# A selective-scan layer with routed experts: GpSimd adds two products per group of four states, TensorE sums three terms

**Trace summary.** How to read it: one execution, slowest core, us unless ns; L and a number is a source line. 1 busy time by engine, 2 the same in 40 slices (tenths; PEclk the granted TensorE clock), 3 DMA queues, 4 the chain that set the end, 5 groups by cost and what they waited for, 6 DMA issues and landing times.

```text
span 770.5 us, 12211 instructions
## 1 busy us (share of the span) xinstructions
PE 646.3 (84%) x3704; PEld 483.5 (63%) x3704; DVE 653.5 (85%) x1062; ACT 359.9 (47%) x638; POOL 466.8 (61%) x252
## 2 busy tenths in 40 slices
PE   2679989988898869968998599869987887788994
PEld 1256666765676546746676467646774665487994
DVE  5088799799979988999899898999799999776663
ACT  1654564472447234644455344734473322264662
POOL 1263595757576748566757664857585765144553
PEclk9879999998899979997999799979988899999998
DMA  4320211031302220212021100402040232325330
GB/s 157 127 107 0 112 69 69 1 116 65 96 1 111 69 97 0 111 68 95 0 111 68 70 27 28 151 20 76 2 163 8 89 138 90 116 61 148 93 98 19
DMA packets 24943, 58.70 MB, mean 76 GB/s; under 512 B 3118, under 2 KB 17458, under 8 KB 20800
## 3 DMA queue, kind: packets, MB, share of 16 engines
q1 hardware_dynamic: 21376, 50.39, 19.1%
q0 software_dynamic: 3088, 7.39, 2.7%
q10 hardware_dynamic: 432, 0.40, 0.2%
HBM read 49.46 MB, written 9.22 MB: 76 GB/s over the span
## 4 chain that ended last, share of the span: by engine, by line
DVE 36%; PE 34%; issue 16%; ACT 5%; POOL 3%; DMA 3%; DVEq 1%; SPq 0%; ACTq 0%; POOLq 0%
PE dv L531 10%; DVE dv L962 10%; PE bank L408 7%; DVE prod L981 7%; PE ysum L547 5%; PE dv L644 4%; PE ysum L658 4%; DVE row L1012 3%; DVE dt L951 3%; DVE k_pool L962 3%; DVE cand L1033 3%; ACT a_bar L785 2%; PE bank L418 2%; DMA pack<-pack_d 1%; POOL rows_d L1378 1%
## 5 line engine op out<-in xcount | busy, mean ns | idle before, releaser
L531 PEld LDWEIGHTS dv<-big,xcT 128*128 128x128 f32 x2048 | 274.5, 207 | 146.3 <-DVE prod L981 99.2
L531 PE MATMUL dv<-big,xcT 128*128 128x129 f32 (+1 forms) x2048 | 297.6, 297 | 70.8 <-DVE prod L981 70.6
L962 DVE TENSOR_TENSOR_SCAN dv<-dv,a_bar 128x512 f32<-128x512 f32 x192 | 232.2, 1221 | 21.3 <-PE dv L531 15.4
L785 ACT ACTIVATE a_bar<-dt,neg_a 128x512 f32<-128x512 f32 x256 | 169.0, 713 | 169.5 <-DVE dt L951 94.3
L1348 POOL TENSOR_TENSOR prod<-k_pool,big 128x1024 f32<-128x1024 f32 x32 | 76.3, 2386 | 117.9 <-DVE k_pool L962 114.0
L981 DVE SCALAR_TENSOR_TENSOR prod<-dv,inv_a,big 128x512 f32<-128x512 f32 x192 | 139.9, 729 | 1.0 <-POOL prod L1359 1.0
L1338 POOL TENSOR_TENSOR big<-pack,bc_T 128x2064 f32<-128x2064 f32 x32 | 119.9, 3760 | 30.5 <-DVE bc_T L926 30.5
L1359 POOL TENSOR_TENSOR prod<-prod 128x1024 f32<-128x1024 f32 x31 | 73.3, 2364 | 29.8 <-DVE prod L981 29.6
L962 DVE TENSOR_TENSOR_SCAN k_pool<-dv,a_bar 128x512 f32<-128x512 f32 x64 | 77.9, 1218 | 14.6 <-PE dv L531 14.5
L1353 POOL TENSOR_TENSOR prod<-prod 128x1024 f32<-128x1024 f32 x31 | 78.9, 2547 | 0.0
L408 PE MATMUL bank<-xn_pad,pack 128*128 128x512 f32 x128 | 59.9, 612 | 5.3 <-ACT xn_pad L702 5.3
(11 more groups left out here) (173 smaller groups left out, 812.5 us busy)
## 6 DMA issues: line engine op xcount, KB each, us to landing
big<-c_scratch SPq DMA_DIRECT2D x32, 1024.0 KB, 5.7
big<-experts_d SPq DMA_DIRECT2D x8, 578.0 KB, 4.4
x_in<-x_d SPq DMA_DIRECT2D x8, 256.0 KB, 5.1
x_res<-x_d SPq DMA_DIRECT2D x8, 256.0 KB, 6.8
xcT<-rows_d SPq DMA_DIRECT2D x15, 129.0 KB, 2.1
skip<-rows_d SPq DMA_DIRECT2D x15, 129.0 KB, 2.1
gate_z<-rows_d SPq DMA_DIRECT2D x10, 129.0 KB, 2.1
rows_d<-pad POOLq DMA_DIRECT2D x1, 1032.0 KB
```

Source lines behind the costliest of these rows:

```text
L531: last = nc.tensor.matmul(to[:, j * P:j * P + w], xcT[p][:, j, h * P:(h + 1) * P], delta[:, s, j, 0:w], start=(j == 0), stop=(j == TILES - 1),
L785: nc.scalar.activation(a_bar[(2 * s + h) % RING][:, :], dt[p][:, h, :], ACT.Exp, scale=neg_a[:, at:at + 1]).then_inc(abar_ready, 1)
L962: nc.vector.tensor_tensor_scan(to, dv[h][s % 2][:, :], a_bar[(2 * s + h) % RING][:, :], 0.0, ALU.add, ALU.mult).then_inc(scanned, 1)
```

**Old kernel.**

- median of three runs: 774.87 us
- the profiled execution's own time, its span: 772.55 us, 770.5 us
- granted TensorE clock, mean: 0.929 of full speed
- busy TensorE: 646.3 us (84%)
- busy VectorE: 653.5 us (85%)
- busy ScalarE: 359.9 us (47%)
- busy GpSimd: 466.8 us (61%)
- chain that ended last: VectorE 36%, TensorE 34%, issue 16%, ScalarE 5%, GpSimd 3%
- 265 to 345 us of the span (about one sequence): TensorE 67.10, VectorE 72.87, GpSimd 53.43 us busy
- 345 to 425 us of the span (about the next): TensorE 71.09, VectorE 75.16, GpSimd 53.40 us busy

**Computes.**

```python
# x: (8, 512, 128); D_INNER 256, 16 states, float32
def step(h, inp):                       # over 512 time steps
    xt, dtt, Bt, Ct = inp
    A_bar = jnp.exp(dtt[..., None] * A)
    B_bar = (A_bar - 1.0) / safe_A * Bt[:, None, :]
    h = A_bar * h + B_bar * xt[..., None]
    y = jnp.einsum('bds,bs->bd', h, Ct) + D * xt      # the sum over 16 states
    return (h, y)
...
x = x + mamba(layernorm(x))             # in_proj, conv of 4 taps, silu, the scan, gate, out_proj
x = x + experts(layernorm(x))           # 8 experts, each token goes to its best one, gelu
```

**Change tried.** Product 3 of a group no longer goes through GpSimd. TensorE takes three terms per group, each for both halves: product 2 through its diagonal in step 0 of the next group, the pair 0 + 1 through the identity in step 1, product 3 through a second set of diagonals in step 2. VectorE multiplies product 3 by C alone. `finish_y` on VectorE and `times_gate` on GpSimd are placed one state earlier, the small buffer `added` is replaced by a part of `dt`, and the setup makes eight more diagonals.

```diff
@@ -68,7 +68,7 @@
 
 
 
-GROUPS, TERMS = S // 4, 2
+GROUPS, TERMS = S // 4, 3
 POOL_STATES = tuple(4 * g + 2 for g in range(GROUPS))
 VEC_STATES = tuple(s for s in range(S) if s not in POOL_STATES)
 NV, NP_ = len(VEC_STATES), len(POOL_STATES)
@@ -156,7 +156,7 @@
         tiny_a = sb("tiny_a", [P, H * S])
         tiny_s = sb("tiny_s", [S, DI])
         inv_a_s = sb("inv_a_s", [S, DI])
-        diag = sb("diag", [P, H, GROUPS, P])
+        diag = sb("diag", [P, H, GROUPS, 2, P])
 
 
         x_in = [sb(f"x_in{i}", [P, TILES, DM]) for i in range(2)]
@@ -165,7 +165,6 @@
         xn, xn_pad = sb("xn", [P, TILES, DM]), sb("xn_pad", [P, TAPS - 1 + L])
         xnT = xn_pad[:, TAPS - 1:]
         abs_p, sig, relu_p, soft = (sb(v, [P, H, L]) for v in ("abs_p", "sig", "relu_p", "soft"))
-        added = sb("added", [P, 2, DM])
         square = [sb(f"square{i}", [P, H, L]) for i in range(2)]
         gate_z = [sb(f"gate_z{i}", [P, H, L]) for i in range(2)]
         xc = sb("xc", [P, H, L])
@@ -229,7 +228,7 @@
         f_xT = [xn[:, i, :] for i in range(4)]
         f_w1 = [relu_p[:, i, :] for i in range(2)]
         f_w2 = [flat(v)[:, 0:EW - FF] for v in (soft, sig, xc, square[1])]
-        biased = [added[:, i, :] for i in range(2)]
+        biased = [dt[0][:, i, 0:DM] for i in range(2)]
         f_h = [abs_p[:, i, :] for i in range(2)]
         f_out = [v[:, c, :] for v in x_in for c in range(TILES)]
 
@@ -262,8 +261,8 @@
             sem("dt_done"), sem("dt_read"), sem("sig_ready"), sem("square_ready"), sem("soft_step"))
         delta_ready, dv_ready, abar_ready, scanned = (
             sem("delta_ready"), sem("dv_ready"), sem("abar_ready"), sem("scanned"))
-        prod_vec, prod_pool, pair_added, trio_added, summed = (
-            sem("prod_vec"), sem("prod_pool"), sem("pair_added"), sem("trio_added"), sem("summed"))
+        prod_vec, prod_pool, pair_added, summed = (
+            sem("prod_vec"), sem("prod_pool"), sem("pair_added"), sem("summed"))
         y_ready, yg_ready, out_done, res_ready = sem("y_ready"), sem("yg_ready"), sem("out_done"), sem("res_ready")
         x1_ready, stats2, mv2_ready, var2_ready, rstd2_ready = (
             sem("x1_ready"), sem("stats2"), sem("mv2_ready"), sem("var2_ready"), sem("rstd2_ready"))
@@ -533,19 +532,19 @@
                                             skip_group_check=True)
                 last.then_inc(dv_ready, 1)
 
-            def add_term(n, g, term, tail=False):
+            def add_term(n, g, term):
                 if term == 0:
                     pe.wait_ge(prod_pool, NP_ * n + g + 1)
-                elif tail:
+                elif term == 1:
+                    pe.wait_ge(pair_added, GROUPS * n + g + 1)
+                else:
                     pe.wait_ge(prod_vec, H * NV * n + vec_halves(4 * g + 4))
-                else:
-                    pe.wait_ge(trio_added, GROUPS * n + g + 1)
                 if g == 0 and term == 0 and not early(n):
                     pe.wait_ge(y_ready, n)
                 for h in range(H):
-                    weights = ident if term == 1 else diag[:, h, g, :]
-                    nc.tensor.matmul(ysum[:, h, :], weights, prod[(2, 3)[term]][:, h, :],
-                                     start=(g == 0 and term == 0), stop=(g == GROUPS - 1 and term == 1),
+                    weights = ident if term == 1 else diag[:, h, g, term // 2, :]
+                    nc.tensor.matmul(ysum[:, h, :], weights, prod[(2, 1, 3)[term]][:, h, :],
+                                     start=(g == 0 and term == 0), stop=(g == GROUPS - 1 and term == 2),
                                      skip_group_check=True).then_inc(summed, 1)
 
             def body(b, p, first=False, last=False):
@@ -556,10 +555,10 @@
                     ahead_of = (b, p, s + 1) if s < S - 1 else (n, 1 - p, 0)
                     if ahead_of[0] is not None:
                         difference(*ahead_of, 0)
-                    if s >= 4 and s % 4 in (1, 2):
-                        add_term(b, s // 4 - 1, s % 4 - 1)
-                    elif s in (1, 2) and not first:
-                        add_term(b - 1, GROUPS - 1, s - 1)
+                    if s >= 4 and s % 4 < TERMS:
+                        add_term(b, s // 4 - 1, s % 4)
+                    elif s < TERMS and not first:
+                        add_term(b - 1, GROUPS - 1, s)
                     if ahead_of[0] is not None:
                         difference(*ahead_of, 1)
                     if first and s == 0:
@@ -685,7 +684,7 @@
             turn_row(0, 0)
             turn_row(0, 1)
             add_term(NB - 1, GROUPS - 1, 0)
-            add_term(NB - 1, GROUPS - 1, 1, tail=True)
+            add_term(NB - 1, GROUPS - 1, 2)
             for k in range(EARLY // FU):
                 tiles(k)
             with pe.Fori(EARLY // FU, FTILES // FU - 1) as k:
@@ -973,17 +972,19 @@
                     if not (early(n) and g == 0):
                         if s % 4 == 0:
                             dve.wait_ge(pair_added, GROUPS * n + g)
-                        elif s % 4 == 1:
-                            dve.wait_ge(trio_added, GROUPS * n + g)
                         else:
-                            dve.wait_ge(summed, SUMS * n + 2 * TERMS * g)
-                at = h * S + s
-                nc.vector.scalar_tensor_tensor(prod[s % 4][:, h, :], dv[h][s % 2][:, :], inv_a[:, at:at + 1],
-                                               c_all[:, s, :], ALU.mult, ALU.mult).then_inc(prod_vec, 1)
+                            dve.wait_ge(summed, SUMS * n + 2 * TERMS * g - (2 if s % 4 == 1 else 0))
+                k = dv[h][s % 2][:, :]
+                if s % 4 == 3:
+                    nc.vector.tensor_tensor(prod[3][:, h, :], k, c_all[:, s, :], ALU.mult).then_inc(prod_vec, 1)
+                else:
+                    at = h * S + s
+                    nc.vector.scalar_tensor_tensor(prod[s % 4][:, h, :], k, inv_a[:, at:at + 1], c_all[:, s, :],
+                                                   ALU.mult, ALU.mult).then_inc(prod_vec, 1)
 
             def finish_y(t, p):
 
-                dve.wait_ge(summed, SUMS * (t + 1) + (4 if isinstance(t, int) and t == NB - 1 else 0))
+                dve.wait_ge(summed, SUMS * (t + 1) + (2 if isinstance(t, int) and t == NB - 1 else 0))
                 nc.vector.tensor_tensor(y[:, :, :], ysum[:, :, :], skip[p][:, :, :],
                                         ALU.subtract).then_inc(y_ready, 1)
 
@@ -1187,7 +1188,7 @@
                         skip_term(n, q, 1)
                     if n is not None and s == 0:
                         statistics(n, q)
-                    if t is not None and s == 3:
+                    if t is not None and s == 2:
                         finish_y(t, q)
                     if t is not None and s == (9 if last else 10):
                         normalise2(t)
@@ -1241,11 +1242,15 @@
             nc.vector.reciprocal(inv_a_s[:, :], inv_a_s[:, :]).then_inc(setup, 1)
             dve.wait_ge(setup, 5)
 
-            for h in range(H):
-                for g in range(GROUPS):
-                    at = h * S + 4 * g + 2
-                    last = nc.vector.tensor_scalar(diag[:, h, g, :], ident, inv_a[:, at:at + 1], None, ALU.mult)
-            last.then_inc(setup, 1)
+            def diagonals(i):
+                for h in range(H):
+                    for g in range(GROUPS):
+                        at = h * S + 4 * g + 2 + i
+                        last = nc.vector.tensor_scalar(diag[:, h, g, i, :], ident, inv_a[:, at:at + 1], None, ALU.mult)
+                last.then_inc(setup, 1)
+
+            diagonals(0)
+            diagonals(1)
             copy_bcT(0)
             softplus_sum(0, 0, 0)
             softplus_sum(0, 0, 1)
@@ -1344,20 +1349,16 @@
                 pool.wait_ge(scanned, 32 * n + 2 * s + 2)
                 pool.wait_ge(c_loaded[s // 4], 16 * (n + 1))
                 if not (early(n) and s < 4):
-                    pool.wait_ge(summed, SUMS * n + 2 * TERMS * (s // 4) - 2)
+                    pool.wait_ge(summed, SUMS * n + 2 * TERMS * (s // 4) - 4)
                 nc.gpsimd.tensor_tensor(prod[2][:, :, :], k_pool[:, :, :],
                                         c_all[:, s:s + 1, :].to_broadcast([P, H, L]), ALU.mult).then_inc(prod_pool, 1)
 
             def add_pair(n, g):
                 pool.wait_ge(prod_vec, H * NV * n + vec_halves(4 * g + 2))
+                if not (early(n) and g == 0):
+                    pool.wait_ge(summed, SUMS * n + 2 * TERMS * g - 2)
                 nc.gpsimd.tensor_tensor(prod[1][:, :, :], prod[0][:, :, :], prod[1][:, :, :],
                                         ALU.add).then_inc(pair_added, 1)
-
-            def add_third(n, g):
-                pool.wait_ge(prod_vec, H * NV * n + vec_halves(4 * g + 4))
-                pool.wait_ge(pair_added, GROUPS * n + g + 1)
-                nc.gpsimd.tensor_tensor(prod[3][:, :, :], prod[1][:, :, :], prod[3][:, :, :],
```

(7 more changed lines are left out.)

**After the run.** Slower: a run takes 4.4% more time than it did.

The changed kernel takes 807.88 us (median, 806.57 to 808.23) against 773.54 us before: ratio 1.0441, 95% interval 1.042 to 1.0463. It is slower by 34 us. The range of the prediction (760 to 790) does not hold it.

What follows compares the result with a forecast made beforehand. It took TensorE to bound states 3 to 6 and VectorE, with TensorE just behind, later; GpSimd was not the bottleneck. 774.9 + 24 - 20 - 5 gave about 774 us, 80% range 760 to 790.

Steps and rivals of the forecast that it cites:

- the list of costs: TensorE's added term per group, in states 4, 8, 12 and 0: about 3.4 us in each of seven sequences, +24 us.
- the gains: -20 us at state 13 in six sequences, and perhaps another 5 us at the end of a sequence.
- The cost of the third term: Per sequence +1.88 us in state 4, about 1 in state 8, perhaps 0.5 in 12, none in 0; +24 us.
- The gain at the routing: State 13: GpSimd's builds end sooner, no longer holding VectorE's small operation; about 3.4 us in six sequences, -20 us.
- The further 5 us: End of a sequence: fewer pauses of TensorE and GpSimd's shorter queue may give back another 5 us.
- The slower side: VectorE held as before, TensorE's terms in full (+39 us): 814 us at worst, 790 if half hidden; over 1% slower: 0.26.

**Why the prediction was wrong.**

The prediction was about 774 us (760 to 790) and no clear change; the kernel took 807.88 us, 4.4% more than before. A state below is one of the 16 steps of a sequence; lengths of stretches are from the profiles, by starts on VectorE.

**The step that failed** is the list of costs. It counted the added time of TensorE's instructions and put nothing for a new wait of VectorE. It did not ask who now reads each buffer. The sum of products 0 and 1 lies in the buffer of product 1; its reader was GpSimd, for which VectorE's products waited 1.0 us in all from 120 to 640 us, and became TensorE, which works in fixed program order and has projections and scan inputs ahead of that term. So VectorE, which sets the pace in the later states, came to stand behind TensorE's queue, 65.8 us in all in the same window. With the pair in a buffer of its own and all other work unchanged the kernel took 766.46 us in place of 807.88: **the new wait is the main cause, 41.4 us**. With product 3 left out of the sum, so that TensorE has two terms as before, the wait costs 42.6 us (756.84 without it, 799.42 with it), so it hardly depends on the added work.

The wait acts in two places per sequence: from residual to output norm 11.91 us against 9.04 us without the wait, and from output norm to routing 20.33 against 16.62 us, or 19.28 against 16.62 us in every second sequence. The wait in the second place is 2.7 us. Where the difference is larger, 3.71 us, TensorE's granted clock is 0.83 of full speed in the stretch, against 1.00 without the wait, one term took 3.61 us against 1.88, and a scan of VectorE waited 1.22 us behind it. TensorE had stood idle for 1.47 and 1.98 us shortly before that term, and for 1.13 us in all in the stretch without the wait. The Trainium skill (TensorE: Matmul & The Clock Gate, What's actually happening) says that "the default state is throttled, and activity releases the throttle"; the clocks of these two stretches agree.

Without the wait the same change takes 766.46 us, 0.8% less than the kernel before and inside the range. That this lies near 774 us is in part luck: the third term was put about 14 us too high, and the gains 8 us too high, as the next paragraphs show.

**The longest wait was worth nothing.** In state 5 VectorE waits 5.04 us. But TensorE works there without a pause: without the wait VectorE is held by TensorE's scan inputs instead (2.69 us before one scan), and the stretch from the input norm to the residual takes 30.29 or 30.30 us with the wait; without it, it takes 30.29 us in four of six sequences, and 30.52 and 31.63 us in the others. The 3.10 and 2.72 us waits cost, because VectorE paces those states.

**The cost of the third term** was put at 24 us: 1.88 us per sequence in the stretch that TensorE rules, 1 us beside the x projection, 0.5 us in state 12. Measured without the wait, three terms against two: 1.54 us in the first (28.75 to 30.29 in four of six sequences), 0.18 us in the second (8.86 to 9.04), none in the third (16.61 to 16.62). The second stretch took 8.37 us in the kernel before; which other part of the change adds the 0.49 us up to 8.86 is not shown. As a whole the third term costs 9.6 us (766.46 against 756.84). With an addition on GpSimd at the place of its old second one, the changed kernel without the wait takes 10.3 us more than the kernel before (783.35 against 773.02); this holds the third term and the small parts of the change together. This term of the sum was more than twice too large. With the addition in place one whole sequence grew from 78.67 to 80.84 us, 2.2 us and not 3.4, and some came back at the end: that kernel is 13.4 us behind the kernel before when the last input statistics start (532.55 against 519.11) and 11.3 us behind at the end of the span (781.8 against 770.5).

**The gain at the routing** was put at 20 us, and is 16.9 us (766.46 without and 783.35 with an addition on GpSimd at the old place). The added one takes 1.90 us, the old one took 2.36. With two terms and no wait the kernel takes 16.2 us less than before (756.84 against 773.02): the same gain, together with the small parts of the change. The reading behind it was right: a VectorE operation of 32 columns took 3.59 us, held until GpSimd's pass ended, and takes 0.19 us once that pass is over before it. The margin is thin: without the wait GpSimd's pass ends 0.08 us before the operation starts (344.19 and 344.27), and its addition put back brings 3.55 us again. The Trainium skill (GPSIMD Engine Reference, Specifications) says that GpSimd shares its SBUF interfaces with VectorE, with contention for VectorE instructions that have two SBUF inputs or run in a 2-port mode. The trace agrees: that operation reads two SBUF tiles, while VectorE's products, which read PSUM and one SBUF tile, take 0.67 to 0.75 us in both kernels.

**The further 5 us** for fewer pauses at the end of a sequence did not appear: that stretch takes 11.32 us where it took 11.42 us, and in the next sequence 14.61 us where it took 14.05 us.

**The slower side** was forecast as 790 to 814 us, which holds the measured time by luck, for its mechanism was another: VectorE held by GpSimd at the routing as before, and TensorE's terms in full. At the routing it was not held, and the terms cost 9.6 us and not 39. (Its lower end is also off by its own sum: 774.9 and half of 39 us make 794, not 790.)

The steps add up: 773.0 before, +10.3 for the third term and the small parts of the change (783.4), -16.9 for the addition that GpSimd no longer makes (766.5), +41.4 for the wait (807.9).

**What to carry to other kernels.**

When work moves from one engine to another, list for each buffer who reads it before and after. A buffer that gets a new reader gives its writer a new wait, and where the reader is an engine with a full queue in fixed order, that wait lasts until what stands ahead in the queue is done (2.7 to 5.0 us each time here). In this kernel the moved work itself cost a quarter of it, 9.6 against 41.4 us. A wait costs where its engine paces the stretch (here 3.10 us of wait cost 2.87 us, and 5.04 us of wait cost nothing where TensorE was the pace), so take its worth from the length of the stretch and not from the table of waits.

**What the runs showed of the hardware.**

- In this kernel a small VectorE operation with two SBUF inputs is held until GpSimd's running instruction ends, and can slip in between two of them. In the kernel before, two of GpSimd's builds of `big` ran from 335.00 for 7.30 us. An operation of 32 columns (L1030) started at 338.20 and took 0.52 us, up to about the border of the two builds; the next one took 3.59 us, up to 342.34. Both take 0.19 us in the changed kernel, where GpSimd is idle then.

```profile
335.00 7.30 POOL L1338 TENSOR_TENSOR big<-pack,bc_T 128x2064 f32<-128x2064 f32 x2
...
338.20 0.52 DVE L1030 TENSOR_TENSOR is_top<-logit,top 128x32 f32<-128x32 f32 x1
338.75 3.59 DVE L1033 SCALAR_TENSOR_TENSOR cand<-is_top,pack 128x32 f32<-128x32 f32 x1
```

- The same seems to happen in every kernel here at the output norm, where it was left alone. Its four operations of 128 columns read one SBUF tile each and write SBUF. They take 5.26 us together, the middle two about 2.4 us each, and each ends within 0.1 us of one of GpSimd's passes (324.71 and 327.03). In the last two sequences of the kernel before, each of the four takes 0.34 to 0.36 us. No run took GpSimd's passes away from this place.

```profile
322.11 5.26 DVE L1012 TENSOR_SCALAR row<-row,mv,rstd 128x128 f32<-128x128 f32 x4
322.35 2.36 POOL L1348 TENSOR_TENSOR prod<-k_pool,big 128x1024 f32<-128x1024 f32 x1 [1.69 <-DVE k_pool L962]
324.67 2.36 POOL L1353 TENSOR_TENSOR prod<-prod 128x1024 f32<-128x1024 f32 x1
```

- The same TensorE work took longer with the wait than without it, at a lower granted clock: 693.7 us busy at a mean clock of 0.943 against 676.4 us at 0.961 with three terms, and 671.4 us at 0.896 against 636.9 us at 0.946 with two. How much of the 41.4 us came through the clock is not separated.
